# Reordering the routing work of a two-expert feed-forward stage: scatters, number tables and transposes moved on four engines

## The chip, the cores and the metric

The kernel runs on one core of a Trainium2 chip. The core has a matrix engine (TensorE, PE in the profile, with its weight loads as PEld), a vector engine (VectorE, DVE), a scalar engine (ScalarE, ACT), a general engine (GpSimd, POOL) and SyncE (SP), which issues DMAs. The engines run side by side; each works through its own instructions in order and waits on semaphores. The metric is the device time of one execution in microseconds (us).

## The reference

Input x has 2 x 2048 = 4096 rows of 256 channels. The result is a feed-forward block, a causal attention and a second feed-forward block with the same weights:

```python
x = x + 0.5 * ffn(layernorm(x))
x = x + attn(layernorm(x))
x = x + 0.5 * ffn(layernorm(x))

def ffn(x):                                   # cut to its core
    xln = ln(x); x = x + sigmoid(xln @ Wr) * (xln @ Wv) @ Wo; state = xln @ Ws
    h = ln(x)
    conf = sigmoid([h @ conf_rwkv.T, h @ conf_trans])          # three experts
    bids = conf * capital_shares * sigmoid(h @ w_diff) + h @ W_aff
    w = argmax(bids)                                           # one winner for each row
    out_e = square(relu(h @ K[e])) @ V[e]                      # e = 0, 1
    out_2 = h @ W1 * sigmoid(state @ W2) @ W3
    return x + out_[w] * conf[w] / (conf[w] + 1e-6)
```

## The kernel before

Each feed-forward block has two parts. Part A goes through 8 groups of 512 rows: layer norm, gates, bids of the three experts, and at the end of a group a scatter of its rows to a table in HBM that is sorted by winner (`routed_rows`). Part B goes through 18 slots: 16 of 256 sorted rows, and two of 128. A slot gathers its rows, applies its one expert and writes the rows back by token. Every fp32 product is made of three matmuls over high and low halves, so each operand is split: ScalarE rounds the high half, and VectorE or GpSimd subtracts it to get the low half.

The two parts overlap. Slots 0 to 7 (`EARLY_SLOTS` = 8) are filled from the first five groups (`KNOWN`), so part B begins while groups 6 and 7 (the last, `last` = 7) still lack bids, winners, ranks and scatters. That rest is woven by hand into the instruction lists of slots 0 to 6. From slot 8 on the slot numbers come from counts of all groups: VectorE works them out in `late_tiles`, `late_places`, `late_starts`, `late_regions`, `late_alone` and `late_numbers`, and the last one sets the semaphore `flag`. The gathers of slot 8 wait for it, for all scatters and for `pads` (three scatters of pad rows).

The instructions of slot j that the text names, in the order in which they depend on each other:

- K(j, 0) and K(j, 1): TensorE, 24 matmuls each, four quarters n = 0 to 3 in all. K(j, 1) reads the buffer `kx`, which `k_in(j)` on GpSimd has loaded from HBM two slots ahead with two DMAs (L1625).
- relu(j, n): ScalarE, two activations (L1019, L1021). square(j, n), n = 0 to 2: ScalarE (L1032), the high half of the square. sq(j, n): VectorE (L1457), the full square.
- gated(j): VectorE, three instructions (L1467, L1469, L1471), then ScalarE, one cast (L1045).
- hr_lo(j, n): GpSimd (L1668), the low half of the square; n = 3 needs ScalarE's cast of gated(j).
- V(j): TensorE, 48 matmuls, waits for hr_lo(j, 3). orow(j): VectorE. send(j): GpSimd, two indirect DMAs (L1675) that write the rows back.
- sT(j), shi(j), slo(j): the transposed rows of slot j on TensorE, and their halves on ScalarE and VectorE.

VectorE's sq has two buffers, so sq(j, 2) waits for hr_lo(j, 0), and the last instruction of gated(j) for hr_lo(j, 1). A GpSimd slot before is: hr_lo 0, 1, 2; a drain (the sequencer waits until the engine is empty); k_in(j+2), which first reads the expert's number from memory; hr_lo 3; send(j-1); and in slots 2 to 5 then a piece of scatter (two indirect DMAs of L1602), in slot 5 also the pads (L1609). TensorE's order is K(j), sT(j+1), V(j-1).

Of the last groups the text names T2 (transpose of the normed rows), h_hi and h_lo (their halves), bids (TensorE, needs h_lo), gates (VectorE, picks the winners), prefix (TensorE, needs gates) and rank (VectorE, needs prefix).

Of the kernel before, what the change touches and what calls it, by code (L numbers as in the profile page):

```python
# [27 lines left out]
GT = 4  # L28
# [643 lines left out]
def ffn_b_tensor(pe, b, f, s):  # L672
# [30 lines left out]
    slot.sT(5, 0)  # L703
    slot.sT(5, 1)
    slot.V(3)
    r.prefix(last)
    for j in range(5, NSLOT):
# [280 lines left out]
def ffn_b_scalar(act, b, f, s):  # L988
    r, last = routing_scalar(act, b, f), NG - 1
# [12 lines left out]
    def relu(j, n):  # L1002
# [4 lines left out]
        if j == EARLY_SLOTS:  # L1007
            act.wait_ge(f["flag"], 1)
        if j and n == 0:
            act.wait_ge(f["hrhi"], 4 * j - 1)  # L1010
        if j == 1 and n == 3:
            act.wait_ge(f["hrhi"], 4 * j + 2)
        if 4 * j + n >= 2:
# [45 lines left out]
    square(0, 2)  # L1059
    relu(0, 3)  # L1060
    relu(1, 0)
    r.h_hi(last - 1)
    gated(0)
    square(1, 0)
    relu(1, 1)
    square(1, 1)
    relu(1, 2)
    sigm(1)
# [373 lines left out]
def ffn_b_vector(dve, b, f, r, s):  # L1442
# [54 lines left out]
    sq(0, 2)  # L1497
    gated(0)
    r.h_lo(last - 1)
    sq(1, 0)  # L1500
    sq(1, 1)
# [8 lines left out]
    for j in range(2, NSLOT):  # L1510
# [147 lines left out]
def ffn_b_gpsimd(pool, b, f, dst, tail, s=None):  # L1658
# [797 lines left out]
```

## Time and profile before

| | us |
|---|---|
| Median of 3 runs (1028.60 to 1031.29) | 1029.66 |
| The profiled execution | 1028.60 |
| Its span, first to last instruction | 1026.9 |
| PE busy (88%) | 903.2 |
| DVE busy (72%) | 734.4 |
| ACT busy (57%) | 589.6 |
| POOL busy (54%) | 555.0 |

The granted TensorE clock was 0.951 of full speed over the span. The profiled execution is 1.7 us longer than its span, and 1.1 us under the median. Part B of the first block lies at 164 to 410 us, that of the second at 776 to 1024 us. The page's waits say which engine stood idle before which instruction and who released it; on an engine that is not the bottleneck such idle time costs nothing.

### The profile page before, as it was taken

To read this page: it belongs to the slowest core of one execution; us is meant where nothing else is said; L and a number is where in the kernel's file an instruction comes from. 1 tells how busy PE (TensorE), PEld (TensorE's weight loads), DVE (VectorE), ACT (ScalarE), POOL (GpSimd) and SP (SyncE) were. 2 spreads that over 40 slices of the span, in tenths; PEclk is the share of its full clock that TensorE was granted. 3 is DMA by queue.
4 is the path that set the end of the run, shared out by engine and by line. 5 is a ranking of instruction groups with operands and counts; after the bars stand their busy time and mean duration, and the time that the engine had idled before them with its cause. 6 is when DMAs were issued, how large, how long until landed. Compare 5 with 4: busy or idle time off the path is not lost.

```text
span 1026.9 us, 20303 instructions
## 1 busy us (share of the span) xinstructions
PE 903.2 (88%) x6490; PEld 834.6 (81%) x6490; DVE 734.4 (72%) x1871; ACT 589.6 (57%) x1279; POOL 555.0 (54%) x656
## 2 busy tenths in 40 slices
PE   7988767979899999789998899888878988899997
PEld 6776647978899999678887688666758878899997
DVE  4679988769866664467676577679987769766663
ACT  3767736644566654355653655777656554555663
POOL 3446666866777775551122001256765775777774
PEclk8988888989999999899999999999988999999999
DMA  7314157454665542310211122303246463755541
GB/s 264 124 64 184 63 181 221 147 170 171 195 215 184 166 145 73 94 58 10 63 63 42 42 64 71 113 22 130 112 145 206 145 212 128 239 168 166 165 153 66
DMA packets 72975, 134.58 MB, mean 131 GB/s; under 512 B 7422, under 2 KB 54398, under 8 KB 72704
## 3 DMA queue, kind: packets, MB, share of 16 engines
q0 software_dynamic: 19232, 73.75, 21.4%
q1 hardware_dynamic: 53632, 59.42, 17.8%
q8 instruction: 62, 1.02, 0.4%
q14 instruction: 49, 0.40, 0.1%
HBM read 89.81 MB, written 44.64 MB: 131 GB/s over the span
## 4 chain that ended last, share of the span: by engine, by line
PE 28%; DVE 17%; ACT 5%; issue 4%; POOL 3%; DMA 2%; SPq 0%; DVEq 0%; POOLq 0%; another core or an unknown queue 0%; ACTq 0%
PE bank L431 17%; PE banks4to L431 4%; PE banks4to L1996 3%; DVE pT_lo L2286 2%; ACT p L2156 1%; PE bank L2008 1%; DVE chunk_max L2276 1%; POOL attn_x L2384 1%; PE banks4to L766 1%; DVE relu_squared L1457 1%; POOL routed_rows L1602 1%; DMA routed_rows<-out_rows,row_index 1%; DVE bn_parts L1358 1%; ACT pT_hi L2165 1%; DVE state_gate L1469 1%
## 5 line engine op out<-in xcount | busy, mean ns | idle before, releaser
L1668 POOL TENSOR_TENSOR hr_lo<-relu_squared,hr_hi 128x512 fp32r<-128x512 f32 (+1 forms) x144 | 179.5, 1259 | 64.5 <-DVE relu_squared L1457 51.3
L431 PE MATMUL bank<-v_hi,hr_hi 128*128 x544 | 156.2, 287 | 9.4 <-POOL hr_lo L1668 8.8
L431 PE MATMUL bank<-v_lo,hr_hi 128*128 x544 | 153.4, 282 | 1.1 <-issue 1.1
L431 PE MATMUL bank<-v_hi,hr_lo 128*128 x544 | 153.5, 282 | 0.6 <-issue 0.5
L1457 DVE TENSOR_TENSOR relu_squared<-relu 128x512 f32<-128x512 f32 (+1 forms) x108 | 102.0, 959 | 36.8 <-ACT relu L1019 20.7
L431 PEld LDWEIGHTS bank<-v_hi,hr_hi 128*128 128x128 f32 x544 | 103.4, 190 | 10.3 <-issue 10.2
L1045 ACT CAST hr_hi<-relu_squared 128x512 fp32r<-128x512 f32 (+1 forms) x36 | 21.5, 596 | 147.2 <-DVE relu_squared L1471 147.2
L431 PEld LDWEIGHTS bank<-v_hi,hr_lo 128*128 128x128 f32 x544 | 103.4, 190 | 1.6 <-issue 1.5
L1448 DVE TENSOR_TENSOR slot_zT_lo<-banks4to,slot_zT_hi 128x512 fp32r<-128x512 f32 (+1 forms) x68 | 42.0, 655 | 87.6 <-ACT slot_zT_hi L999 80.4
L431 PEld LDWEIGHTS bank<-v_lo,hr_hi 128*128 128x128 f32 x544 | 103.2, 190 | 1.0 <-issue 0.9
L1602 POOL DMA_INDIRECT routed_rows<-out_rows,row_index x64 | 66.3, 1036 | 48.8 <-DVE row_index L1201 32.6
L1019 ACT ACTIVATE relu<-bank,slot_k_bias,slot_relu 128x256 f32<-128x256 f32 (+1 forms) x144 | 71.4, 546 | 31.4 <-PE bank L431 16.2
L1564 POOL TENSOR_SCALAR rsqrt_work<-mean_var 128x4 f32<-128x4 f32 x16 | 5.5, 343 | 147.2 <-DVE mean_var L1116 147.0
L431 PE MATMUL bank<-slot_zT_hi,kx_hi 128*128 128x256 f32 (+1 forms) x288 | 82.9, 288 | 0.0
L431 PE MATMUL bank<-slot_zT_hi,kx_lo 128*128 128x256 f32 (+1 forms) x288 | 82.3, 286 | 0.0
L431 PE MATMUL bank<-slot_zT_lo,kx_hi 128*128 128x256 f32 (+1 forms) x288 | 81.9, 284 | 0.0
L2156 ACT ACTIVATE p<-banks4to,minus_row_max 128x512 f32<-128x512 f32 (+2 forms) x80 | 49.7, 628 | 35.3 <-DVE minus_row_max L2279 28.7
L1032 ACT ACTIVATE hr_hi<-relu 128x512 fp32r<-128x512 f32 (+1 forms) x108 | 66.1, 612 | 5.6 <-POOL out_rows L1592 3.4
L2165 ACT CAST pT_hi<-bank 128x512 fp32r<-128x512 f32 (+1 forms) x72 | 39.2, 564 | 39.9 <-PE bank L2008 39.3
L2286 DVE TENSOR_TENSOR pT_lo<-bank,pT_hi 128x512 fp32r<-128x512 f32 (+1 forms) x72 | 47.0, 658 | 18.9 <-ACT pT_hi L2165 18.4
L431 PE MATMUL bank<-zT_hi,w_hi 128*128 128x512 f32 x96 | 43.4, 452 | 17.0 <-DVE r_gate L1338 14.1
L1469 DVE SCALAR_TENSOR_TENSOR state_gate<-relu,slot_relu,state_gate 128x512 f32<-128x512 f32 (+1 forms) x36 | 55.6, 1544 | 1.3
(334 smaller groups left out, 3148.7 us busy)
## 6 DMA issues: line engine op xcount, KB each, us to landing
kx_hi<-first_product_halves POOLq DMA_DIRECT2D x36, 512.0 KB
kx_lo<-first_product_halves POOLq DMA_DIRECT2D x36, 512.0 KB
slot_z<-routed_rows SPq DMA_DIRECT2D x60, 256.0 KB
slot_row<-routed_rows SPq DMA_DIRECT2D x30, 258.0 KB
attn_x<-x_after_ffn SPq DMA_DIRECT2D x16, 256.0 KB, 2.9
attn_out<-x_after_ffn SPq DMA_DIRECT2D x16, 256.0 KB, 2.7
x_after_attention<-attn_out SPq DMA_DIRECT2D x16, 256.0 KB, 2.1
x_rows<-x_after_attention SPq DMA_DIRECT2D x8, 512.0 KB, 4.5
```

The lines of the kernel that those rows point to most:

```text
L431: mm = pe.matmul(outv, w(pw), m(pm), start=(n_first and k == 0), stop=(n_last and k == 2))
L1019: last = act.activation(b.r[n % 2][:, h, 0:m], raw, ACT.Relu, bias=b.kb[:, j, at:at + 1], scale=b.fl[:, j:j + 1])
L1032: act.activation(b.hr[j % 2][0][:, 2 * q:2 * q + 2, 0:m], b.r[n % 2][:, :, 0:m], ACT.Square).then_inc(f["hrhi"], 1)
L1448: dve.tensor_tensor(b.sh[j % 2][1][:, part, :, 0:n], slot_bank(b, j, part).rearrange("p (c n) -> p c n", c=CC)[:, :, 0:n], b.sh[j % 2][0][ ...
L1457: dve.tensor_tensor(b.sq[n % 2][:, :, 0:width(j)], one, one, ALU.mult).then_inc(f["sq"], 1)
L1469: r.link(dve.scalar_tensor_tensor(gate, one, b.fl[:, j:j + 1], gate, ALU.mult, ALU.max))
L1602: pool.indirect_dma_start(routed, bass.IndirectOffsetOnAxis(b.posi[g % 2][:, t:t + 1].bitcast(U32), 0), b.rows[g % 2][:, t, :], None).then ...
L1668: pool.tensor_tensor(b.hr[j % 2][1][:, 2 * q:2 * q + 2, 0:m], b.sq[n % 2][:, :, 0:m], b.hr[j % 2][0][:, 2 * q:2 * q + 2, 0:m].bitcast(F32) ...
L1996: mm = pe.matmul(out[:, at:at + n], b.kq[pw][:, q, 0, t * P:(t + 1) * P], part, start=(k == 0 and i == 0 and not last), stop=(k == 2), ski ...
L2156: act.activation(b.p[s % 2][t][:, c * KEYS:c * KEYS + w], bank(("S", s, t, c))[:, 0:w], ACT.Exp, bias=b.nbias[:, s % 2, t:t + 1], accum_ou ...
L2165: act.copy(b.pT[m % 2][0][:, 0:w], b.bank(m % 2)[:, 0:w]).then_inc(a["pthi"], 1)
L2286: dve.tensor_tensor(b.pT[m % 2][1][:, 0:w], b.bank(m % 2)[:, 0:w], b.pT[m % 2][0][:, 0:w].bitcast(F32), ALU.subtract).then_inc(a["ptlo"], 1)
```

## The change

In part B of both blocks:

- GpSimd: the scatters and pads move from the end of a slot to between hr_lo 1 and hr_lo 2 of a later slot (those of group 6 from slots 2 and 3 to 3 and 4, those of group 7 from slots 4 and 5 all to slot 5, the pads from 5 to 6). hr_lo(j, 3) moves ahead of the drain and of k_in(j+2), in every slot from 2 on.
- VectorE: sq(1, 0) before h_lo of group 6; rank of group 7 before orow(3); `late_starts` behind orow(4); `late_alone` from the end of slot 5 to slot 6.
- ScalarE: the cast gated(0) before relu(1, 0), and h_hi of group 6 behind square(1, 1). relu(j, 0) waits for `hrhi` in slot 2 alone, and relu(1, 3) no longer.
- TensorE: prefix of group 7 before V(3) instead of behind it.

```diff
--- before.py
+++ after.py
@@ -702,8 +702,8 @@
     slot.K(4, 1)
     slot.sT(5, 0)
     slot.sT(5, 1)
+    r.prefix(last)
     slot.V(3)
-    r.prefix(last)
     for j in range(5, NSLOT):
         slot.K(j, 0)
         slot.K(j, 1)
@@ -1006,10 +1006,8 @@
             act.wait_ge(f["early"], 1)
         if j == EARLY_SLOTS:
             act.wait_ge(f["flag"], 1)
-        if j and n == 0:
+        if j == 2 and n == 0:
             act.wait_ge(f["hrhi"], 4 * j - 1)
-        if j == 1 and n == 3:
-            act.wait_ge(f["hrhi"], 4 * j + 2)
         if 4 * j + n >= 2:
             act.wait_ge(f["sq"], 4 * j + n - 1)
         for h in range(2):
@@ -1058,12 +1056,12 @@
     sigm(0)
     square(0, 2)
     relu(0, 3)
+    gated(0)
     relu(1, 0)
-    r.h_hi(last - 1)
-    gated(0)
     square(1, 0)
     relu(1, 1)
     square(1, 1)
+    r.h_hi(last - 1)
     relu(1, 2)
     sigm(1)
     relu(1, 3)
@@ -1496,8 +1494,8 @@
     r.rank(last - 2)
     sq(0, 2)
     gated(0)
+    sq(1, 0)
     r.h_lo(last - 1)
-    sq(1, 0)
     sq(1, 1)
     slo(2, 0)
     slo(2, 1)
@@ -1517,6 +1515,7 @@
         elif j == 5:
             r.late_places()
         elif j == 6:
+            r.late_alone()
             r.late_numbers()
         if j + 1 < NSLOT:
             slo(j + 1, 0)
@@ -1529,17 +1528,15 @@
             r.rank(last - 1)
         elif j == 4:
             r.win(last)
-        elif j == 5:
-            r.late_starts()
+            r.rank(last)
         orow(j - 1)
         if j == 3:
             r.bid_sum(last)
         elif j == 4:
-            r.rank(last)
             r.late_tiles()
         elif j == 5:
+            r.late_starts()
             r.late_regions()
-            r.late_alone()
         if s and 0 <= j - EARLY_SLOTS - 2 < A_ITEMS:
             split_lo(dve, attention_plan(b), j - EARLY_SLOTS - 2, j - EARLY_SLOTS - 1, s.a_hi, s.a_lo)
     orow(NSLOT - 1)
@@ -1694,18 +1691,20 @@
     for j in range(2, NSLOT):
         hrlo(j, 0)
         hrlo(j, 1)
+        if j == 3:
+            tail.scatter(last - 1, range(0, 2))
+        elif j == 4:
+            tail.scatter(last - 1, range(2, GT))
+        elif j == 5:
+            tail.scatter(last)
+        elif j == 6:
+            tail.pads()
         hrlo(j, 2)
+        hrlo(j, 3)
         pool.drain()
         if j + 2 < NSLOT:
             tail.k_in(j + 2)
-        hrlo(j, 3)
         send(j - 1)
-        if j in (2, 3):
-            tail.scatter(last - 1, range(2 * j - 4, 2 * j - 2))
-        elif j in (4, 5):
-            tail.scatter(last, range(2 * j - 8, 2 * j - 6))
-        if j == 5:
-            tail.pads()
     send(NSLOT - 1)
     pool.wait_ge(f["o_out"][0], 16 * (ST * PAIRS // 2 + 1))
     pool.wait_ge(f["o_out"][1], 16 * (ST * PAIRS // 2 + 1))
```

GpSimd, slot 3 of the first block. `hr_lo` with `relu_squared_95` just ahead of the sends is hr_lo(3, 3), the DMAs of `kx` are k_in(5). Before, from hr_lo(3, 2):

```order
L1668 TENSOR_TENSOR hr_lo<-relu_squared_94,hr_hi 128x512 [waits f_sq,f_hrhi]
L1621 TENSOR_LOAD slot_numbers
L1621 ISA x2
L1625 ISA [waits f_Ks]
L1625 DMA kx_hi<-first_product_halves 128x1024
L1625 ISA
L1625 DMA kx_lo<-first_product_halves 128x1024
L1668 TENSOR_TENSOR hr_lo<-relu_squared_95,hr_hi 128x512 [waits f_sq,f_hrhi]
L1675 DMA x_after_ffn<-slot_out_97,token_index 4096x256 [waits f_orow]
L1675 DMA x_after_ffn<-slot_out_97,token_index 4096x256
L1602 DMA routed_rows<-out_rows_72,row_index 12800x770 [waits f_rowz,f_posr,f_res,f_z2]
L1602 DMA routed_rows<-out_rows_72,row_index 12800x770
```

After, from the scatter's first half:

```order
L1599 DMA routed_rows<-out_rows_72,row_index 12800x770 [waits f_rowz,f_posr,f_res,f_z2]
L1599 DMA routed_rows<-out_rows_72,row_index 12800x770
L1665 TENSOR_TENSOR hr_lo<-relu_squared_94,hr_hi 128x512 [waits f_sq,f_hrhi]
L1665 TENSOR_TENSOR hr_lo<-relu_squared_95,hr_hi 128x512 [waits f_sq,f_hrhi]
L1618 TENSOR_LOAD slot_numbers
L1618 ISA x2
L1622 ISA [waits f_Ks]
L1622 DMA kx_hi<-first_product_halves 128x1024
L1622 ISA
L1622 DMA kx_lo<-first_product_halves 128x1024
L1672 DMA x_after_ffn<-slot_out_97,token_index 4096x256 [waits f_orow]
L1672 DMA x_after_ffn<-slot_out_97,token_index 4096x256
```

The scatter stands two subtractions ahead of k_in instead of behind the sends, and both subtractions now stand ahead of the load of the slot's number. The drain, which these lists do not show, stands ahead of TENSOR_LOAD in both.

ScalarE, from the last relu of slot 0 in the first block (`hT_hi` is h_hi of group 6, `hr_hi` from `relu_squared_95` the cast gated(0)). Before:

```order
L1019 ACTIVATE relu_92<-bank,slot_k_bias,slot_relu 128x256 [waits f_sq,f_hrhi,f_Ks]
L1019 ACTIVATE relu_92<-bank,slot_k_bias,slot_relu 128x256
L865 CAST hT_hi<-banks4to 128x512 [waits f_T2,f_bid]
L865 CAST hT_hi<-bank 128x512 [waits f_T2]
L1045 CAST hr_hi<-relu_squared_95 128x512 [waits f_sq]
L1032 ACTIVATE hr_hi<-relu_92 128x512 [waits f_relu]
L1019 ACTIVATE relu_93<-banks4to,slot_k_bias,slot_relu 128x256 [waits f_sq,f_Ks]
L1019 ACTIVATE relu_93<-banks4to,slot_k_bias,slot_relu 128x256
L1032 ACTIVATE hr_hi<-relu_93 128x512 [waits f_relu]
```

After:

```order
L1043 CAST hr_hi<-relu_squared_95 128x512 [waits f_sq]
L1017 ACTIVATE relu_92<-bank,slot_k_bias,slot_relu 128x256 [waits f_sq,f_Ks]
L1017 ACTIVATE relu_92<-bank,slot_k_bias,slot_relu 128x256
L1030 ACTIVATE hr_hi<-relu_92 128x512 [waits f_relu]
L1017 ACTIVATE relu_93<-banks4to,slot_k_bias,slot_relu 128x256 [waits f_sq,f_Ks]
L1017 ACTIVATE relu_93<-banks4to,slot_k_bias,slot_relu 128x256
L1030 ACTIVATE hr_hi<-relu_93 128x512 [waits f_relu]
L865 CAST hT_hi<-banks4to 128x512 [waits f_T2,f_bid]
L865 CAST hT_hi<-bank 128x512 [waits f_T2]
```

h_hi moved behind both squares, and the cast ahead of relu(1, 0).

TensorE, around prefix of group 7 in the first block (`winner_bf` are its operands, L818 reads the slot's row of V for V(3), L794 the expert of K(5, 0)). Before:

```order
L431 MATMUL bank<-v_hi,hr_lo 128x256
L431 MATMUL bank<-v_lo,hr_hi 128x256
L530 MATMUL banks4to<-winner_bf,tri_sb 128x12 [waits f_e]
L531 MATMUL banks4to<-winner_bf,tri_sb 128x12
L532 MATMUL banks4to<-winner_bf,tri_sb 128x3
L794 TENSOR_LOAD slot_numbers
```

After:

```order
L530 MATMUL banks4to<-winner_bf,tri_sb 128x12 [waits f_e]
L531 MATMUL banks4to<-winner_bf,tri_sb 128x12
L532 MATMUL banks4to<-winner_bf,tri_sb 128x3
L818 TENSOR_LOAD slot_numbers [waits f_orow,f_hrlo]
L818 ISA x2
```

prefix moved from behind the 48 matmuls of V(3) to ahead of them; the wait for `e`, which gates sets, now stands ahead of V(3).

## Rows read from the trace of the kernel before

**Rows 1.** Two stretches by engine (PE, PEld, DVE, ACT, POOL busy, clock, DMA).
```profile
188.58:286.47 97.89, 84.44 (x650) 82.08 (x649) 77.89 (x199) 50.59 (x106) 67.45 (x65) 0.93 0.54 178
...
286.47:372.74 86.27, 86.27 (x730) 86.27 (x729) 57.24 (x83) 54.26 (x117) 62.48 (x57) 1.00 0.54 171
```

**Rows 2.** Timeline of POOL, slots 7 and 8: start, length, instruction, idle before.
```profile
282.71 2.56 POOL L1668 TENSOR_TENSOR hr_lo<-relu_squared,hr_hi 128x512 fp32r<-128x512 f32 x2
286.35 1.40 POOL L1668 TENSOR_TENSOR hr_lo<-relu_squared,hr_hi 128x512 fp32r<-128x512 f32 x1 [1.09 <-DVE relu_squared L1457]
289.40 0.58 POOL L1625 DMA_DIRECT2D kx_hi<-first_product_halves  x1 [1.65 <-issue]
...
290.59 1.30 POOL L1668 TENSOR_TENSOR hr_lo<-relu_squared,hr_hi 128x512 fp32r<-128x512 f32 x1
292.07 1.32 POOL L1675 DMA_INDIRECT x_after_ffn<-slot_out,token_index  x1 [0.18 <-issue]
...
294.72 2.56 POOL L1668 TENSOR_TENSOR hr_lo<-relu_squared,hr_hi 128x512 fp32r<-128x512 f32 x2
```

**Rows 3.** Timeline of POOL, slot 1 to slot 2.
```profile
194.18 2.50 POOL L1668 TENSOR_TENSOR hr_lo<-relu_squared,hr_hi 128x512 fp32r<-128x512 f32 x2 [0.83 <-ACT hr_hi L1032]
199.21 0.62 POOL L1625 DMA_DIRECT2D kx_hi<-first_product_halves  x1 [2.53 <-issue]
...
200.71 1.05 POOL L1675 DMA_INDIRECT x_after_ffn<-slot_out,token_index  x1 [0.30 <-issue]
202.07 1.01 POOL L1675 DMA_INDIRECT x_after_ffn<-slot_out,token_index  x1 [0.30 <-issue]
203.10 1.30 POOL L1668 TENSOR_TENSOR hr_lo<-relu_squared,hr_hi 128x512 fp32r<-128x512 f32 x1
```

**Rows 4.** Timeline of POOL, DVE and ACT, slot 6.
```profile
270.68 2.52 POOL L1668 TENSOR_TENSOR hr_lo<-relu_squared,hr_hi 128x512 fp32r<-128x512 f32 x2
...
272.06 1.69 DVE L1457 TENSOR_TENSOR relu_squared<-relu 128x512 f32<-128x512 f32 x1 [1.20 <-POOL hr_lo L1668]
...
273.89 1.38 POOL L1668 TENSOR_TENSOR hr_lo<-relu_squared,hr_hi 128x512 fp32r<-128x512 f32 x1 [0.70 <-DVE relu_squared L1457]
...
274.18 1.64 DVE L1469 SCALAR_TENSOR_TENSOR state_gate<-relu,slot_relu,state_gate 128x512 f32<-128x512 f32 x1
...
276.58 0.62 ACT L1045 CAST hr_hi<-relu_squared 128x512 fp32r<-128x512 f32 x1 [6.56 <-DVE relu_squared L1471]
```

**Rows 5.** Timeline of POOL, hr_lo(6, 3), and PE, start of V(6), V(15), V(17).
```profile
278.59 1.28 POOL L1668 TENSOR_TENSOR hr_lo<-relu_squared,hr_hi 128x512 fp32r<-128x512 f32 x1
...
280.68 0.38 PE L431 MATMUL bank<-v_hi,hr_hi 128*128 x1 [0.99 <-POOL hr_lo L1668]
...
390.32 0.36 PE L431 MATMUL bank<-v_hi,hr_hi 128*128 x1
...
405.96 0.38 PE L431 MATMUL bank<-v_hi,hr_hi 128*128 x1 [1.52 <-POOL hr_lo L1668]
```

**Rows 6.** Timeline of POOL, first subtraction of slot 17.
```profile
400.26 1.65 POOL L1668 TENSOR_TENSOR hr_lo<-relu_squared,hr_hi 128x256 fp32r<-128x256 f32 x2
```

**Rows 7.** Timeline of ACT, DVE and PE, transposed halves and bids.
```profile
178.75 0.62 ACT L1045 CAST hr_hi<-relu_squared 128x512 fp32r<-128x512 f32 x1
...
210.19 0.62 ACT L1045 CAST hr_hi<-relu_squared 128x512 fp32r<-128x512 f32 x1 [7.39 <-DVE relu_squared L1471]
...
215.07 0.68 DVE L1141 TENSOR_TENSOR hT_lo<-bank,hT_hi 128x512 fp32r<-128x512 f32 x1
...
180.79 0.39 PE L518 MATMUL banks4to<-hT_hi,w_bid 128*128 128x512 f32 x1
...
789.85 0.69 DVE L1471 TENSOR_TENSOR relu_squared<-relu,state_gate 128x512 f32<-128x512 f32 x1
...
794.09 0.39 PE L518 MATMUL banks4to<-hT_hi,w_bid 128*128 128x512 f32 x1
```

**Rows 8.** Timeline of DVE, last cast of the last group's winners.
```profile
236.77 0.16 DVE L1178 CAST winner_bf<-winner_counts 128x3 bf16<-128x3 f32 x1
```

## The prediction

> **What bounds the kernel now.** I read the page first, then the waits of TensorE, then the stretches and timelines of part B. TensorE is busy 88% of the span, and the chain that ended last runs over its matmuls, so a stall of TensorE in part B moves the end one for one: after the block the next phase needs all its rows. Part B has two regimes. In slots 8 to 14 TensorE never stands: 86.27 us of 86.27 busy, 12.32 us per slot, full clock [rows 1]. In slots 2 to 7 it takes 97.89 us, of which it is busy 84.44, at clock 0.93 [rows 1]; six slots at 12.32 would take 73.9. Of the 24 us more, 13.5 are idle and the rest is the last groups' own matmuls and the lower clock; the change works on that loss. But GpSimd is nearly as long: from hr_lo(7, 0) at 282.71 to hr_lo(8, 0) at 294.72 are 12.01 us, with no idle time behind its sends [rows 2]. It is 0.3 us a slot from being the bound, and the change edits its order in every slot from 2 on.
>
> **The change part by part.**
>
> *hr_lo(j, 3) ahead of drain and k_in, slots 2 to 15.* Before, drain and number load (1.65 us idle ahead of the first kx DMA) and the two kx DMAs (289.40 to 290.59: 1.19 us) run while ScalarE and VectorE finish gated(j); hr_lo(j, 3) comes right behind [rows 2]. After, hr_lo(j, 3) waits for gated(j), and all this comes behind it, ahead of the sends and of hr_lo(j+1, 0). From hr_lo(j, 3) to hr_lo(j+1, 0) it then takes 1.30 + 1.65 + 1.19 + 0.18 + 2.65 (sends, 292.07 to 294.72) = 6.97 us [rows 2]. Slot 1 already has the new order: its second subtraction starts 1.25 into 194.18 + 2.50, at 195.43, and hr_lo(2, 0) at 203.10, 7.67 us, of which the idle time ahead of kx is 2.53 [rows 3]; with 1.65 in its place, as behind a subtraction that stands alone, 6.79. I take 6.8.
>
> From hr_lo(j, 0) to hr_lo(j, 3) there is a chain over three engines, and slot 6 shows it with hr_lo 0 and 1 back to back, as they will be behind the sends: hr_lo(6, 0) at 270.68, sq(6, 2) started at 272.06 but took 1.69, and ended 0.55 behind hr_lo(6, 1) (273.20): it was held until that one was through; then L1469 took 1.64 beside hr_lo(6, 2), and ScalarE's cast ended at 277.20 [rows 4]. That is 6.52, and 6.6 with the start of hr_lo 3. The sum is a loop of 6.8 + 6.6 = 13.4 us per slot that goes round without TensorE, against 12.32: 1.1 us per slot. I time GpSimd from start to start of its instructions. The Trainium skill (Perfetto Trace Analysis, GPSIMD Engine Instruction) asks for just that, since the recorded spans there don't add up; by the spans the loop would be 0.1 longer.
>
> With h the start of hr_lo(7, 0), hr_lo(15, 0) is at h + 8 x 13.4 = h + 107.2. V(j) starts 0.8 behind the end of hr_lo(j, 3) where it waits for it (278.59 + 1.3 to 280.68) [rows 5], so V(15) at h + 107.2 + 6.6 + 1.3 + 0.8 = h + 115.9. With h as before, 398.6 against 390.32 [rows 5]: 8.3 us, less than 8 x 1.1 + 2 since V had slack over GpSimd. Tail: hr_lo(16, 0) at h + 120.6; in a half slot hr_lo 3 starts 4.1 behind hr_lo 0 (400.26, and 405.96 less 0.9 and 0.7) [rows 5, 6]; 0.7 for it, 0.6 for drain and gap, 2.6 for send(15), which stood ahead of the last wait before; hr_lo(17, 0) at h + 128.6, with h as before 411.3 instead of 400.26 [rows 6]. The block ends 11.0 later. Ends: 0 if V keeps its slack in every slot, 13 at 6.97 a slot.
>
> *Scatters between hr_lo 1 and hr_lo 2.* An indirect DMA costs 1.36 start to start [rows 3]. There GpSimd waits for sq(j, 2) anyway, and L1469 is free of hr_lo 2. A slot with two: 2.5 + 2.7 + 2.5 (the subtractions in pairs) + 2.5 (idle) + 1.5 (199.21 to 200.71) + 2.4 (sends) = 14.2 [rows 2, 3]. Four in slot 5: 16.9. Three pads in slot 6: 15.5. With slot 2 at 13.4, slots 2 to 6 are at least 74.2, against 203.10 to 282.71 = 79.6 before [rows 2, 3]. On top come waits for VectorE (gates, rank and, in slot 6, the number tables ahead of slo(7)): between 0 and the whole 5.4; I take 2.4. Gain 3.0.
>
> *h_hi of group 6 behind square(1, 1).* In slot 3 exactly this row of work stands between the cast gated (210.19) and the end of h_lo (215.75): 5.56 us [rows 7]. From 178.75 it gives 184.3, and bids started at 180.79: TensorE stands 3.5 us with sT(2), V(0) and bidT queued behind. VectorE needs bidT before gated(1), and the subtractions of slot 1 and all of slot 2 follow. In the second block gated can be cast from 790.6 (789.85 + 0.69), h_lo ends at 796.2 and bids were at 794.09: 2.1 us [rows 7]. The rest of slot 1 has waits of its own that cover a part; I let 2.6 and 1.4 through to hr_lo(2, 0). Ends: 0, and 5 with the clock lowered behind the stall.
>
> *prefix before V(3).* gates ended at 236.93 [rows 8], some 3.5 us behind the start of V(3) before. hr_lo(4, 0) comes earlier against it now, so I expect 1 to 2.5 us of stall on TensorE with V(3) and K(5, 0) queued behind. It is hidden at the end as long as GpSimd is the bound (V(3) isn't needed until send(3)); without that cover up to 2.5 per block.
>
> *rank of group 7 earlier, late_starts and late_alone later.* Same instructions, on VectorE; they are in the 2.4 above. pads a slot later delay the gather of slot 8 by some 2 us past its old time, which TensorE meets with V(6) waiting behind it; the loop of GpSimd doesn't pass there. Ends 0 and 3. *Waits for hrhi removed:* ScalarE waits there for its own earlier instruction, long done; 0, at most 0.05 a slot on an engine with idle time in each slot [rows 4].
>
> **Sum.** First block: h moves by 2.6 - 3.0 = -0.4, the end by 11.0 - 0.4 = 10.6. Second: 1.4 - 3.0 = -1.6, so 9.4. Together 20.0 us on the profiled execution's 1028.6 = 1048.6; it lies 1.1 under the median of the runs shown, so 1049.7.
>
> **Rivals.**
>
> *VectorE gets in between the subtractions.* If sq(j, 2) ran at once behind hr_lo(j, 0) instead of behind hr_lo(j, 1), the loop would be shorter by the time it was held in slot 6, 272.06 to 273.20, less a little, say 1.0, 12.4, and TensorE would stay the bound; what is left is the tail, 2.6 per block, less 2.0 for h, so about 1033. For it: sq(6, 2) was started 0.1 behind the release. Against it: hr_lo(6, 1) had started by then, and sq(6, 2) ended behind it [rows 4]. The Trainium skill (SBUF — State Buffer, SBUF: two separate sides) calls the port pair of the two engines an exclusive lock that goes to whoever starts first; by that rule, the trace agrees. 8%.
>
> *The drain is cheap behind hr_lo 3 (faster).* The 1.65 us are drain plus number load, and I can't tell from the rows whether they run from the end of the subtraction or also need VectorE to be quiet. If they shrink to 0.2, the loop is 11.95, TensorE stays the bound at 12.32, and what counts is the early part: in slots 2 to 6 the chain falls by another 8, of which TensorE's own work lets about 4 through per block. 1029.7 - 2 x (4 + 1) = 1020. Decided at a loop under 12.32. Against it: 2.53 in slot 1, where hr_lo 3 stands ahead of the drain [rows 3]. 12%.
>
> *More than the loop.* kx is now issued 2.95 us behind the start of hr_lo(j, 3), and K(j+2, 1) wants it 10.9 behind it (V 2.1, its 5.8, K 3.0); before there were 12 us and more. If the load takes longer, or the clock falls in the new stalls of 1.1 us (V(6) behind 0.99 ran on [rows 5], slots 2 to 7 have 0.93 on average [rows 1]), a slot costs 1.5 more: 1029.7 + 20 + 2 x 5 = 1060. 10%.
>
> **How the numbers follow.** Forecast 70%, own range 1041 to 1057 (the loop between 13.2 and 13.6, h between -3 and +3 per block). A measurement of this kernel tells 0.3%, 3 us, from no change. Faster by more: 0.13. Within: 0.07. Slower: 0.80, the forecast, the third rival and half of the first. Range 1033 to 1058: it reaches down to the first rival and leaves out the 12% below it and half of the 10% above.
>
> **What would show it.** Slots 8 to 14 at 13.4 us each instead of 12.32, GpSimd's idle time of about 1.65 between hr_lo(j, 3) and kx, sq(j, 2) at 1.7 in each slot, and TensorE waiting about 1.1 us for hr_lo ahead of each V. Bids of group 6 waiting 2 to 3.5 us for h_lo. hr_lo(7, 0) within 3 us of 282.7. The prediction is wrong if slots 8 to 14 stay at 12.32; then the early part alone decides.

## The result and the profile after

The changed kernel takes 1071.95 us (median of 4 runs, 1071.44 to 1075.52); the kernel before took 1030.47 in the same comparison. The ratio is 1.041 (95% interval 1.037 to 1.044): 42 us slower, where 20 were forecast; it is also 14 us above the top of the forecast range (1058). The profiled execution took 1073.81 us, 1.9 above the median; its span is 1072.1 at a mean clock of 0.930.

The page's first part, busy time of each engine (share of the span):

```profile
PE 925.1 (86%) x6490; PEld 853.0 (80%) x6490; DVE 738.3 (69%) x1871; ACT 587.5 (55%) x1279; POOL 545.9 (51%) x656
```

The two stretches that answer to [rows 1], from K(2, 0) to K(8, 0) and from there to K(15, 0), same columns:

```profile
196.01:296.47 100.46, 84.80 (x649) 83.23 (x648) 76.78 (x197) 50.32 (x106) 61.74 (x59) 0.90 0.54 174
296.47:389.85 93.38, 88.20 (x730) 86.53 (x729) 57.65 (x81) 54.26 (x117) 58.38 (x55) 1.00 0.53 155
```

In the second stretch TensorE, which never stood before, now idles 5.2 us in 93.38. It first lives on its lead over GpSimd: K(9, 0) follows K(8, 0) by 12.3 us as before, K(10, 0) comes 12.7 behind that, and from there on the steps are 13.5 to 14.0. The clock is full, so this is a wait and not a slow engine. The timeline of GpSimd in slots 8 and 9 shows the wait (start, length, instruction, idle before), against [rows 2]:

```profile
306.97 2.55 POOL L1665 TENSOR_TENSOR hr_lo<-relu_squared,hr_hi 128x512 fp32r<-128x512 f32 x2
310.23 1.39 POOL L1665 TENSOR_TENSOR hr_lo<-relu_squared,hr_hi 128x512 fp32r<-128x512 f32 x1 [0.70 <-DVE relu_squared L1455]
313.63 1.28 POOL L1665 TENSOR_TENSOR hr_lo<-relu_squared,hr_hi 128x512 fp32r<-128x512 f32 x1 [2.01 <-ACT hr_hi L1043]
316.55 0.58 POOL L1622 DMA_DIRECT2D kx_hi<-first_product_halves  x1 [1.64 <-issue]
...
318.03 1.05 POOL L1672 DMA_INDIRECT x_after_ffn<-slot_out,token_index  x1 [0.30 <-issue]
...
320.40 2.55 POOL L1665 TENSOR_TENSOR hr_lo<-relu_squared,hr_hi 128x512 fp32r<-128x512 f32 x2
```

From hr_lo(8, 0) to hr_lo(8, 3) are 6.66 us, from there to hr_lo(9, 0) 6.77: a loop of 13.43, with 2.01 us of waiting for ScalarE's cast and then 1.64 of drain and load, one behind the other. The starts of hr_lo(7, 0) and hr_lo(15, 0) are 108.6 us apart, 96.7 before:

```profile
293.52 1.32 POOL L1665 TENSOR_TENSOR hr_lo<-relu_squared,hr_hi 128x512 fp32r<-128x512 f32 x1
...
402.15 1.30 POOL L1665 TENSOR_TENSOR hr_lo<-relu_squared,hr_hi 128x512 fp32r<-128x512 f32 x1
```

But hr_lo(7, 0) itself comes at 293.52 instead of 282.71 [rows 2]. Rows of TensorE's timeline, bids of group 6 and prefix with V(3) behind it, show where the early slots lose time:

```profile
186.53 0.51 PE L518 MATMUL banks4to<-hT_hi,w_bid 128*128 128x512 f32 x1 [1.93 <-DVE hT_lo L1139]
...
242.06 0.18 PE L530 MATMUL banks4to<-winner_bf,tri_sb 128*128 128x12 bf16 x1 [3.48 <-DVE winner_bf L1176]
243.21 0.58 PE L431 MATMUL bank<-v_hi,hr_hi 128*128 x1 [0.92 <-issue]
```

The whole of V(3) behind that stall against V(8), both 48 matmuls of V (PE busy, clock, DMA share, GB/s; the first holds two more records):

```profile
243.21:251.83 8.62, 8.62 (x50) 0.65 0.14 56
...
315.71:321.50 5.79, 5.79 (x48) 1.00 0.89 254
```

The granted clock is 0.65 in it, in part of it the lower of the two levels, and V(3) takes 2.8 us more. Below, the length of slot j is the time from the start of hr_lo(j, 0) to that of hr_lo(j+1, 0). Slots 4 and 6 take 18.3 and 18.4 us (17.2 and 12.0 before), and VectorE's timeline in them has two very long instructions:

```profile
237.17 3.12 DVE L1161 TENSOR_TENSOR expert_bids<-expert_bids,bid_rows 128x12 f32<-128x12 f32 x1
...
274.50 3.21 DVE L1307 TENSOR_TENSOR table_work_slots<-table_work_slots 128x11 f32<-128x11 f32 x1
```

Each works on 11 or 12 elements a lane; their neighbours take 0.17 us. Beside the first runs a pair of subtractions, hr_lo(4, 0) and (4, 1), beside the second the pair of slot 6 (275.14 to 277.67):

```profile
237.74 2.51 POOL L1665 TENSOR_TENSOR hr_lo<-relu_squared,hr_hi 128x512 fp32r<-128x512 f32 x2
```

VectorE's instruction ends when the pair is over (237.17 + 3.12 = 240.29 against 240.25), not between the two, although its record starts 0.57 us ahead of the pair's. The gates are held as long in the kernel before (3.13 us), so this alone doesn't lengthen slot 4; in slot 6 it holds the number tables, ahead of slo(7).

### The profile page after: what moved, and what is told of

The parts are those of the page before. It is cut to its first block, busy times and chain, and to the rows that moved or that the text cites. A ratio compares the mean times of both kernels' runs of the same rounds, so it can differ in the third digit from the quotient of the medians.

```text
span 1072.1 us, 20295 instructions
## 1 busy us (share of the span) xinstructions
PE 925.1 (86%) x6490; PEld 853.0 (80%) x6490; DVE 738.3 (69%) x1871; ACT 587.5 (55%) x1279; POOL 545.9 (51%) x656
## 4 chain that ended last, share of the span: by engine, by line
PE 19%; DVE 19%; issue 8%; POOL 5%; ACT 5%; DMA 2%; POOLq 2%; SPq 0%; DVEq 0%; ACTq 0%
PE bank L431 10%; PE banks4to L1995 3%; PE banks4to L431 2%; DVE state_gate L1467 2%; PE bank L2007 2%; DVE pT_lo L2285 1%; ACT p L2155 1%; POOL out_x L1672 1%; POOLq L1704 1%; DVE chunk_max L2275 1%; POOL attn_x L2383 1%; POOL hr_lo L1665 1%; DVE relu_squared L1469 1%; DMA kx_lo<-first_product_halves 1%; ACT pT_hi L2164 1%
## 5 line engine op out<-in xcount | busy, mean ns | idle before, releaser
L431 PE MATMUL bank<-v_hi,hr_hi 128*128 x544 | 161.2, 296 | 22.5 <-POOL hr_lo L1665 19.3
L431 PE MATMUL bank<-v_hi,hr_lo 128*128 x544 | 157.6, 290 | 0.0
L431 PE MATMUL bank<-v_lo,hr_hi 128*128 x544 | 157.3, 289 | 0.0
L431 PEld LDWEIGHTS bank<-v_hi,hr_hi 128*128 128x128 f32 x544 | 108.1, 199 | 27.1 <-issue 27.0
L431 PEld LDWEIGHTS bank<-v_hi,hr_lo 128*128 128x128 f32 x544 | 108.0, 199 | 0.1
L431 PEld LDWEIGHTS bank<-v_lo,hr_hi 128*128 128x128 f32 x544 | 107.6, 198 | 0.0
L1446 DVE TENSOR_TENSOR slot_zT_lo<-banks4to,slot_zT_hi 128x512 fp32r<-128x512 f32 (+1 forms) x68 | 42.0, 655 | 85.8 <-ACT slot_zT_hi L999 79.3
L431 PEld LDWEIGHTS bank<-slot_zT_hi,kx_hi 128*128 128x128 f32 x288 | 56.7, 197 | 2.3 <-DMA kx_lo<-first_product_halves 2.3
```

The source lines that it names most:

```text
L431: mm = pe.matmul(outv, w(pw), m(pm), start=(n_first and k == 0), stop=(n_last and k == 2))
L1446: dve.tensor_tensor(b.sh[j % 2][1][:, part, :, 0:n], slot_bank(b, j, part).rearrange("p (c n) -> p c n", c=CC)[:, :, 0:n], b.sh[j % 2][0][ ...
```

## The experiments

A profiled execution can lie 5 us off its median. The first K(0, 0) started between 161.3 and 167.6 us in the 18 profiles (the two kernels and the runs below), over the same code. Part B varies too at its start: from K(0, 0) to hr_lo(2, 0) the 13 profiles that have the first slots in the old order took 37.2 to 42.7 us (mean of both blocks 39.3), the 5 that have them in the new order 40.1 to 43.5 (mean 42.2). So totals are compared by the ratio of timed runs (us are the ratio's excess times 1030.4), and parts by distances inside part B.

**1. hr_lo 3 alone.**

```diff
-        pool.drain()
-        if j + 2 < NSLOT: tail.k_in(j + 2)
         hrlo(j, 3)
+        pool.drain()
+        if j + 2 < NSLOT: tail.k_in(j + 2)
         send(j - 1)
```

> Edit: the kernel before, with hr_lo(j, 3) ahead of the drain and k_in in slots 2 to 17, and nothing else. Theory (a loop of GpSimd, VectorE and ScalarE of 13.4 us goes round without TensorE): slots 8 to 14 at 13.4 us instead of 12.32, as in the changed kernel (13.43), about 11 us per block from slot 7 on, 22 together; slots 2 to 7, where it costs 1.1 us too wherever GpSimd is the bound, up to 3 us more per block: 1050 to 1058. Rival (the loop is 13.4 only because of what the other edits did ahead of it): slots 8 to 14 stay at 12.3 and the time stays within 3 us of 1030.

1069.21 us, ratio 1.038 (1.035 to 1.041), +39. The loop is confirmed: hr_lo(7, 0) to hr_lo(15, 0) takes 109.2 and 108.1 us, each step 13.4 to 14.1. The early slots were a miss: slots 2 to 6 take 85.9 instead of 79.6 us (17.1, 16.5, 18.2, 20.3, 13.9), 6.3 per block where at most 3 were expected.

**2. The changed kernel without it.**

```diff
-        hrlo(j, 3)
         pool.drain()
         if j + 2 < NSLOT: tail.k_in(j + 2)
+        hrlo(j, 3)
```

> Edit: the changed kernel with hr_lo(j, 3) put back behind k_in in every slot; scatters, pads, prefix, the first slots and the number tables stay as changed. Theory (the loop costs 11 per block, and the rest of the 41 us, some 19, comes from the early slots and their clock): 1072 - 22 = 1050, slots 8 to 14 at 12.3, slots 2 to 7 still at 80 to 84 us. Rival (the early slots are slow because hr_lo 3 stands ahead of k_in there as well): slots 2 to 7 fall back to 80 and less, and the time is within 5 us of 1030.

1046.19 us, ratio 1.015 (1.011 to 1.019), +15. The rest of the change costs 15 us without hr_lo 3 (the expectation said some 19). Slots 2 to 6 take 81.3; slots 7 to 14, with 97.6, are near before's 96.7.

**3 and 4. Prefix, put back in the changed kernel, and alone in the kernel before.** The diff is that of run 4; run 3 is its reverse.

```diff
+    r.prefix(last)
     slot.V(3)
-    r.prefix(last)
```

> Edit: the changed kernel with prefix of the last group behind V(3) again. Theory 1 (prefix waits 4.5 us for the gates with V(3) and K(5, 0) queued behind it, and V(3) then runs at the lower clock, 8.6 instead of 5.9 us; slot 5 of GpSimd waits for it): the stretch hr_lo(4, 0) to hr_lo(5, 0) falls from 18.3 by 4 to 6 us, so 1072 - 10 = 1062. Theory 2 (it is hidden, GpSimd is the bound, as predicted): 1072 within 3.

1065.67 us, ratio 1.036 (1.032 to 1.040), 4 below the changed kernel by ratio, 6 by medians. Slots 4 and 5 fall from 18.3 + 19.1 to 17.0 + 17.6 us.

> Edit: the kernel before, with prefix of the last group ahead of V(3), and nothing else. Putting it back in the changed kernel gave 1072 to 1065.7, 1.3 and 1.5 us per block in the slots 4 and 5 and the rest in stretches that the edit doesn't touch. Theory (a stall of 2 to 4 us of TensorE with K(5, 0) behind, of which slots 4 and 5 pass on 2.5 to 3): 1030 + 5 to 6 = 1035 to 1036. Rival (in the order of before TensorE's slack over GpSimd covers it, as was predicted): 1030 within 2.

1038.68 us, ratio 1.0078 (1.0049 to 1.0108), +8.0. In its trace TensorE waits for the gates, and V(3) starts behind:

```profile
239.24 0.18 PE L530 MATMUL banks4to<-winner_bf,tri_sb 128*128 128x12 bf16 x1 [3.39 <-DVE winner_bf L1178]
240.12 0.38 PE L431 MATMUL bank<-v_hi,hr_hi 128*128 x1 [0.65 <-issue]
```

Slot 4 grows from 17.2 to 19.9 and 19.6 us. So prefix was not hidden, with either order of GpSimd: K(5, 0) is queued behind V(3), and the relus of slot 5 and hr_lo(5, 0) follow from it.

**5 and 6. The order of the first slots on ScalarE and VectorE, put back and alone.**

```diff
+    gated(0)
     relu(1, 0)
-    r.h_hi(last - 1)
-    gated(0)
     square(1, 0)
     relu(1, 1)
     square(1, 1)
+    r.h_hi(last - 1)
```

This is ScalarE's part of the diff of run 6; with it go sq(1, 0) ahead of h_lo and the waits for `hrhi`. Run 5 is the reverse.

> Edit: the changed kernel with the first two slots of ScalarE and VectorE as before (gated(0) behind h_hi of group 6, h_lo ahead of sq(1, 0), and the waits for hrhi). Theory (bids wait 2 to 3.5 us for h_lo, most of which reaches slot 2): hr_lo(2, 0) 2 to 3 us earlier against K(0, 0), 1072 - 4 = 1068. Rival (the stall also lowers the clock for the slots behind, V(0) took 6.9 instead of 5.9 us): 1072 - 8 = 1064 or less. Third: hidden by slot 1's other waits, 1072 within 3.

1063.47 us, ratio 1.033 (1.030 to 1.037), 8 below the changed kernel. From K(0, 0) to hr_lo(2, 0) it takes 40.1 and 39.8 us instead of 42.3 and 41.7. In these two profiles that accounts for 4.1, and slots 2 to 6 for another 1.4.

> Edit: the kernel before with the changed order of ScalarE and VectorE in slots 0 and 1 (gated(0) first, h_hi of group 6 behind square(1, 1), sq(1, 0) ahead of h_lo, waits for hrhi removed), and nothing else. Theory (bids wait 2 to 3.5 us for h_lo; in the changed kernel the first slots took 3.6 and 1.9 us longer): 1030 + 4 to 6 = 1035, all of it ahead of hr_lo(2, 0). Rival (also a lower clock behind it, as the 8.5 us in the changed kernel suggest): 1039.

1037.40 us, ratio 1.0072 (1.0048 to 1.0096), +7.4. bids wait 0.95 us in the first block, and hr_lo(2, 0) comes 3.7 later against K(0, 0). In the second block they wait 3.43, and hr_lo(2, 0) comes only 0.2 later, the end of the block 1.3. So the cost doesn't follow the stall block by block: one profile of each kernel can't resolve it, since this stretch alone varies by more (see above). The means over all profiles, 42.2 against 39.3, give 2.9 us per block, 5.8 of the 7.4; where the rest lies isn't settled.

**7. The moved scatters and pads alone**, hr_lo 3 behind k_in.

```diff
         hrlo(j, 1)
+        if j == 3: tail.scatter(last - 1, range(0, 2))
+        elif j == 4: tail.scatter(last - 1, range(2, GT))
+        elif j == 5: tail.scatter(last)
+        elif j == 6: tail.pads()
         hrlo(j, 2)
...
         send(j - 1)
-        if j in (2, 3): tail.scatter(last - 1, range(2 * j - 4, 2 * j - 2))
-        elif j in (4, 5): tail.scatter(last, range(2 * j - 8, 2 * j - 6))
-        if j == 5: tail.pads()
```

> Edit: the kernel before, with the scatters and pads between hr_lo 1 and hr_lo 2 of later slots as in the changed kernel; hr_lo(j, 3) stays behind k_in. In the changed kernel with hr_lo 3 put back the slots 2 to 6 took 12.7, 15.3, 18.0, 17.6, 17.7 (before: 15.4, 14.2, 17.2, 20.8, 12.0). Theory (slots 4 and 6 are held there by VectorE and by prefix, which this kernel leaves as they were): slots 2 to 6 at 12.7, 15.3, 17.0, 17.6, 15.5 = 78.1 against 79.6, so 1030 - 3 = 1027. Rival (the four scatters and pads only move, slots 4 and 6 keep 17 to 18): 1033.

1038.42 us, ratio 1.0066 (1.0043 to 1.0089), +6.8: slower, against my theory. Slots 2 to 5 did get shorter (12.7, 15.2, 15.9, 18.9 = 62.8 with the hundredths, against 67.6), but slots 6, 7 and 8 took 16.4, 13.7 and 12.8. TensorE stood for the gather of slot 8:

```profile
282.86 1.97 PE L766 MATMUL banks4to<-ident_sb,slot_z 128*128 128x128 f32 x8 [2.72 <-DMA slot_z<-routed_rows]
```

**8. The same with the pads at the end of slot 5, as before.**

```diff
-        elif j == 6: tail.pads()
...
         send(j - 1)
+        if j == 5: tail.pads()
```

> Edit: the kernel before with the moved scatters, but the pads at the end of slot 5 as before. With the pads in slot 6 it took 1038.4: the pads ended at 273.4 instead of 270.7 us, the transposes sT(8) started at 282.9 instead of 278.7, and K(8, 0) at 291.0 instead of 286.5. Theory (the gather of slot 8 waits for the pads, and TensorE for the gather): pads end at 269 to 270, sT(8) back at 278 to 279, 3 to 4 us per block come back, 1031, and 1028 if the 5 us that slots 2 to 5 gained reach the end. Rival (slots 6 to 8 are late because of VectorE's number tables, which haven't moved): 1038.

1031.04 us, ratio 1.0015 (0.9999 to 1.0031). The pads start at 263.33 instead of 269.78 us, and the transposes need no wait:

```profile
278.86 1.03 PE L766 MATMUL banks4to<-ident_sb,slot_z 128*128 128x128 f32 x8
```

So the later pads were most of the cost of run 7 (5.3 of 6.8 us by ratio). The 5 us that slots 2 to 5 had gained don't reach the end: slots 5 and 6 take 21.6 and 13.8 us here.

**9. Both edits of GpSimd**, the diffs of runs 1 and 7 together.

> Edit: the kernel before with both of GpSimd's edits, hr_lo(j, 3) ahead of k_in and the moved scatters. Alone they gave 1069 (+39) and 1038 (+6 to 7). Theory (the moved scatters fill GpSimd's wait for VectorE, which is worth more where GpSimd is the bound of every slot: slots 2 and 3 take 17.1 and 16.5 with hr_lo 3 alone, 14.6 and 13.7 in the changed kernel): slots 2 to 6 at 80 to 81 instead of 86, 1069 - 2 x 5 = 1059. Rival (the costs simply add): 1075.

1058.07 us, ratio 1.026 (1.025 to 1.028), +27.0, where the single costs add to 39.3 + 6.8 = 46.1. Slots 2 to 6 take 14.5, 13.6, 16.9, 17.4, 17.4 = 79.9 us instead of 85.9: two scatter DMAs fit into a wait, once GpSimd is the bound.

**10. VectorE's rank and number tables put back in the changed kernel.**

```diff
         elif j == 6:
-            r.late_alone()
             r.late_numbers()
...
-            r.late_starts()
             r.late_regions()
+            r.late_alone()
```

(late_starts back ahead of orow(4), rank back behind orow(3)).

> Edit: the changed kernel with rank of the last group, late_starts and late_alone where they were on VectorE. Theory (slot 6 takes 18.4 instead of 15.5 because late_alone and late_numbers, 7.5 us beside two subtractions, stand ahead of slo(7) and so of K(7, 0)): slot 6 near 15.5 to 16, up to 1 us given back in slot 5: 1072 - 2 x 2 = 1068. Rival (VectorE has the same work wherever it stands, and is the bound of slots 4 to 6 together): the sum of slots 4 to 6 stays at 55.8, 1072 within 3.

1070.19 us, ratio 1.038 (1.034 to 1.042). Slot 6 falls from 18.4 to 17.4 us, slots 4 and 5 stay at 18.3 and 19.0; 1 us per block in the trace, not told from nothing by the times. The tables' place matters little; the 15.5 of the theory wasn't reached.

**11. hr_lo 3 alone, without the drain.**

```diff
         hrlo(j, 3)
-        pool.drain()
         if j + 2 < NSLOT: tail.k_in(j + 2)
```

> Edit: the kernel before with hr_lo(j, 3) ahead of k_in, as in the run that gave 1069, and without the drain in slots 2 to 17. In slot 0, where no drain stands ahead of k_in(2), its DMAs start 0.2 us behind the subtraction. Theory (the loop of 13.4 holds 1.65 us of drain and number load between hr_lo(j, 3) and kx): 1.65 falls to 0.2 to 0.4, the loop to 12.0 to 12.2, TensorE is the bound again in slots 8 to 14 (12.3 each): 1069 - 2 x (9 + 5) = 1041. Rival 1 (the 1.65 us are the load of the number, and stay): 1069 within 3. Rival 2 (the time goes into a longer wait of the DMAs or of the sends behind): slots 8 to 14 between 12.8 and 13.4.

1039.92 us, ratio 1.0075 (1.0046 to 1.0103), 31.5 us below run 1 by ratio and 29 by medians. GpSimd's timeline, with kx right behind the subtraction:

```profile
292.29 1.29 POOL L1668 TENSOR_TENSOR hr_lo<-relu_squared,hr_hi 128x512 fp32r<-128x512 f32 x1 [2.00 <-ACT hr_hi L1045]
293.52 0.58 POOL L1625 DMA_DIRECT2D kx_hi<-first_product_halves  x1
```

GpSimd goes round in 12.1 us, and TensorE, at 12.33 a slot, is the bound again. So the 1.65 us come from the drain. But they aren't all spent in it. The records of GpSimd's sequencer, which the timeline leaves out (times in ns, first and last start in us), show slot 8 of the changed kernel first and this kernel's slot 7 behind it:

```profile
L1704 POOLq DRAIN  x1: 1724/1724/1724, 313.6 to 313.6; - x1
L1618 POOLq TENSOR_LOAD <-slot_numbers x1: 285/285/285, 315.3 to 315.3; - x1
...
L1621 POOLq TENSOR_LOAD <-slot_numbers x1: 287/287/287, 292.3 to 292.3; - x1
```

With the drain the sequencer waits from 313.6 to 315.3, 0.4 us past the end of the subtraction (313.63 + 1.28); only then does it load the number and prepare kx, which starts at 316.55, 1.2 later. Without the drain it does the same 1.2 us of work (292.3 to 293.52) while the subtraction runs. The drain's own share is thus about 0.4 us, and the larger share is the load that can't run ahead behind it. A kernel with the load ahead of the drain, which would separate the two by time, wasn't run.

**12. The kernel before, without the drain.**

```diff
         hrlo(j, 2)
-        pool.drain()
         if j + 2 < NSLOT: tail.k_in(j + 2)
         hrlo(j, 3)
```

> Edit: the kernel before without the drain of slots 2 to 17; hr_lo(j, 3) stays behind k_in. With the drain gone kx starts 0.2 us instead of 1.65 behind hr_lo(j, 2), its two DMAs take 1.19, so GpSimd would be free for hr_lo(j, 3) 0.1 us ahead of the end of ScalarE's cast instead of 0.9 behind it. Theory (drain and load are partly hidden there): 0.8 us a slot where GpSimd is the bound, slots 2 to 6, none in slots 8 to 14, where TensorE stays at 12.3: 1031 - 2 x 3 to 4 = 1024. Rival (slots 2 to 6 are held by VectorE and TensorE): 1031 within 2.

1037.58 us, ratio 1.0055 (1.0034 to 1.0076): slower, against both. Part B is as long as before (246.3 + 245.3 us against 244.7 + 245.9), but the program ends 8.1 us behind the last send instead of 2.1:

```profile
1026.02 0.97 POOL L1675 DMA_INDIRECT out_x<-slot_out,token_index  x1 [3.68 <-DVE slot_out L1481]
```

That row ends at 1026.99, the span at 1035.1. GpSimd's own drain at the end of the program takes 6.2 us in this trace, and 0.2 in the kernel before:

```profile
L67 POOLq DRAIN  x1: 6187/6187/6187, 1028.7 to 1028.7; - x1
...
L67 POOLq DRAIN  x1: 207/207/207, 1026.5 to 1026.5; - x1
```

Its drain behind the first block does the same (L315, 6.19 instead of 0.21 us). The kernels of runs 11 and 13 show the same 6 us at the end. So with the drain go 31.5 us of run 1's 39, and 37.5 without this tail.

**13. k_in between hr_lo 0 and hr_lo 1, no drain.**

```diff
         hrlo(j, 0)
+        if j + 2 < NSLOT: tail.k_in(j + 2)
         hrlo(j, 1)
         hrlo(j, 2)
-        pool.drain()
-        if j + 2 < NSLOT: tail.k_in(j + 2)
         hrlo(j, 3)
```

> Edit: the kernel before, without the drain of slots 2 to 17, k_in(j+2) between hr_lo(j, 0) and hr_lo(j, 1), and hr_lo(j, 3) right behind hr_lo(j, 2). It tests what holds sq(j, 2) at 1.7 us: if it is the subtraction beside it, sq(j, 2) falls to 0.7, since GpSimd then issues DMAs for 1.4 us. A slot is then bounded by hr_lo 0 (1.3), k_in (1.4), hr_lo 1 (1.3), VectorE's and ScalarE's end of gated (1.4), hr_lo 3 (1.3) and the sends (3.0) = 9.7 to 10.5 us, TensorE at 12.3 stays the bound in slots 8 to 14, and the early slots gain at least as much as without the drain alone: 1020 to 1026. Rival (sq(j, 2) is slow by itself, or the DMA instructions hold VectorE too): sq(j, 2) stays at 1.7, and the time at that of the run without the drain.

1041.45 us, ratio 1.010 (1.008 to 1.012). sq(9, 2) takes 0.73 us instead of the 1.70 of run 1 and of the changed kernel, but it starts only when slo(10) ends, at 299.94, near the end of hr_lo(9, 1): no proof of what holds it, and the next subtraction is 4.4 us behind hr_lo(9, 0), 3.3 in the other order. Nothing is gained.

**14. The drain where GpSimd waits anyway.**

```diff
         hrlo(j, 2)
         pool.drain()
+        hrlo(j, 3)
         if j + 2 < NSLOT: tail.k_in(j + 2)
-        hrlo(j, 3)
```

> Edit: hr_lo(j, 3) ahead of k_in, as in the run that gave 1069, but the drain stays between hr_lo(j, 2) and hr_lo(j, 3), where GpSimd waits 2.0 us for ScalarE's cast. Theory (the 1.65 us ahead of kx are nearly all drain, and the drain is free where the engine waits anyway): kx starts 0.2 to 0.4 behind hr_lo(j, 3), slots 8 to 14 at 12.1 to 12.3, the last drain of the program takes 0.2 again instead of 6.2: 1040 - 6 = 1034. Rival 1 (the number load can only start once the engine is empty, whoever asks): the idle time ahead of kx stays at 1.65, slots at 13.4, 1069. Rival 2 (a fixed 0.5 us of load stays): slots at 12.5, 1040.

1033.81 us, ratio 1.0026 (1.0007 to 1.0045), +2.7, against +39 with the drain one line further down. The subtraction still waits 2.01 us for ScalarE, the drain lies inside that, the number is loaded while the subtraction runs, and kx follows at once:

```profile
295.55 1.29 POOL L1668 TENSOR_TENSOR hr_lo<-relu_squared,hr_hi 128x512 fp32r<-128x512 f32 x1 [2.01 <-ACT hr_hi L1045]
296.78 0.58 POOL L1625 DMA_DIRECT2D kx_hi<-first_product_halves  x1
```

**15. The diffs of runs 14 and 8 together.**

> Edit: the kernel before with hr_lo(j, 3) ahead of k_in, the drain between hr_lo(j, 2) and hr_lo(j, 3), the moved scatters, and the pads at the end of slot 5. Theory (the hidden drain makes the GpSimd slot as short as before, the moved scatters fill waits): as the run with the pads in slot 5 alone or up to 3 us better, 1026 to 1031. Rival (each of them gains only slack that TensorE or VectorE takes back): within 3 us of 1031. Third (hr_lo(j, 3) of the last slots stands ahead of the sends and delays the end): 1034.

1030.00 us, ratio 0.9997 (0.9983 to 1.0011): no version beat the kernel before. The time lies in the theory's range and in the rival's, so it doesn't tell them apart; slots 2 to 6, at 79.2 and 79.3 us, are as long as before.

**16. Scatters between hr_lo 0 and hr_lo 1** in the kernel of run 9.

```diff
         hrlo(j, 0)
+        if j == 3: tail.scatter(last - 1, range(0, 2))
...
         hrlo(j, 1)
-        if j == 3: tail.scatter(last - 1, range(0, 2))
...
         hrlo(j, 2)
```

> Edit: both of GpSimd's edits as in the run that gave 1058, with the scatters and pads of slots 3 to 6 between hr_lo(j, 0) and hr_lo(j, 1) instead of between 1 and 2. There L1163 took 3.17 us and L1278 3.22 us on VectorE, each beside a pair of subtractions, and the gates, slo and sq(j, 2) stood behind. Theory (VectorE is held for the whole pair; with DMA issues between the two it gets in after one): L1163 and L1278 fall by about 1.2 us, slots 4 to 6 by 1 us each: 1058 - 2 x 3 = 1052. Rival (hr_lo(j, 1), which the last instruction of gated(j) waits for, is later by the scatters, and that takes it back): 1058 within 3, or slower in slot 5, where four scatters stand between.

1065.03 us, ratio 1.033 (1.030 to 1.036), 7 us slower than run 9. The mechanism shows (L1163 of group 7 runs outside of any subtraction):

```profile
236.30 0.17 DVE L1163 TENSOR_TENSOR expert_bids<-expert_bids,bid_rows 128x12 f32<-128x12 f32 x1
```

but the scan L1173 now takes 1.92 us beside hr_lo(4, 1), and slots 3 and 4 take 15.5 and 18.4 us instead of 13.6 and 16.9. The theory of a gain fell.

## Why the prediction was right in direction and wrong in size

The sum was 20.0 us, and the measured time lies above the range that was given. Inside part B the profiled execution is 41.1 longer (from K(0, 0) to the last V 266.7 and 265.0 us against 244.7 and 245.9), and 4.1 of its span's 45.2 lie in code that the change doesn't touch. By the terms, first and second block:

| from, to | forecast | after | what the runs show |
|---|---|---|---|
| K(0, 0) to hr_lo(2, 0) | +2.6, +1.4 | +3.6, +1.9 | runs 5, 6: the new order of slots 0 and 1; +2.9 each by the means of all profiles |
| hr_lo(2, 0) to hr_lo(7, 0) | -3.0, -3.0 | +4.4, +4.4 | runs 3, 9, 10 |
| hr_lo(7, 0) to hr_lo(15, 0) | +10.5, +10.8 | +11.9, +11.6 | runs 1, 11, 14: the drain |
| hr_lo(15, 0) to the last V | +0.5, +0.2 | +2.1, +1.3 | first block: lower clock in V(17); second: open |

In the first block V(17) waited 4.17 us, and its 25 matmuls then took 4.63 us instead of 3.09 at a mean granted clock of 0.63 instead of 1.00:

```profile
429.21 0.38 PE L431 MATMUL bank<-v_hi,hr_hi 128*128 x1 [4.17 <-POOL hr_lo L1665]
```

*The loop was right.* Slots 8 to 14 at 13.4 to 14.1, made of 6.8 and 6.6 us, the idle time of 1.65 ahead of kx and TensorE waiting for hr_lo (5.2 us in five waits, V(10) to V(14)) are all in the trace. The few slots above 13.4 are the 1.4 and 0.8 us by which the term fell short. The rival of a cheap drain fell in the changed order. Where the drain is away its loop came true (12.1 against 11.95, TensorE the bound), but not its time: it said 1020, and run 11 took 1039.92, with slots 2 to 6 at 80.7 and 82.0 us. The rival of VectorE in between fell: sq(j, 2) takes 1.70 in slots 7 to 15 of the changed kernel. In slots 2 to 6, where the prediction expected 1.7 too, it takes 0.69, so there the order in time isn't that of the loop.

*The term for waits in slots 2 to 6 failed.* This is the step that carries most of the miss. I counted GpSimd's chain slot by slot, 74.2 us, and put one lump of 2.4 on it for VectorE, inside bounds of 0 to 5.4. With GpSimd's edits alone (run 9) it is 79.9 - 74.2 = 5.7, above the upper bound: the slots that GpSimd's chain doesn't set stood at 16.9 (slot 4, chain 14.2), 17.4 (slot 6, chain 15.5) and 14.5 (slot 2, chain 13.4). In slot 4 the gates have an instruction of 3.17 us there, in slot 6 the number tables stand ahead of slo(7); that these set the two slots is argued from the order of the rows and not shown, since in run 16 the gates' instruction fell to 0.17 us and slot 4 grew all the same. A lump over five slots hid that the second chain had to be followed slot by slot.

*"Hidden as long as GpSimd is the bound" failed for prefix.* The stall was forecast at 1 to 2.5 us; it is 3.48 plus 0.92 until V(3) starts, and V(3) takes 2.8 longer at the lower clock. I named K(5, 0) as queued behind it, but took the cover from V(3)'s consumer alone, send(3); GpSimd's next slot starts from K(5, 0). In run 4, where V(3) started 4.04 us late, it took 7.5 us at a clock of 0.77, against 5.9 at full clock before. Undoing it gives 3.0 us per block back in slots 2 to 6, and alone it costs 8.0 us in all.

*The late h_hi was in its bounds*, and somewhat dearer: alone the new order of slots 0 and 1 costs 7.4 instead of 4.0. That it does so by the stall is only in part shown (run 6). The stall was not 3.5 and 2.1 but 1.93 in the first block of the changed kernel, where K(1, 1) itself ended later, and 3.45 in the second.

*Late tables:* about 1 us per block in slot 6 (run 10), which the lump should have held. So in slots 2 to 6 the miss of 7.4 per block is 3.3 for GpSimd's edits (79.9 against 76.6), 3.0 for prefix and 1.1 for the tables; twice that is 14.8 of the 21.1 that the sum lacked inside part B, and the rest is 1.0 and 0.5 in the first slots, 1.4 and 0.8 in the loop and 1.6 and 1.1 at the block's end. The split is rough: run 5 gave 0.8 and 0.6 back in slots 2 to 6 as well, so these costs overlap a little.

Two of the prediction's own sums are slightly off: its slot with two scatters adds up to 14.1 and not 14.2, and the parts that it names for "slower" to 0.84 and not 0.80. Neither changes the forecast.

The timed costs add up as well: 27.0 (run 9) + 8.0 + 7.4 = 42.4, against 42.0 measured. Each has an interval of 1.5 to 3 us to either side, and prefix undone in the changed kernel gives back 4 by ratio and not 8, so that they meet within 0.4 us is luck. The only strong interaction is inside GpSimd's own order: hr_lo 3 and the scatters together cost 19 us less than one by one.

## What to carry to other kernels

A drain is free where its engine waits anyway. Where it stands behind the last wait of a loop, every turn pays for it, and for the loads behind it that its sequencer could otherwise do ahead: one line of order was worth 37 us here (runs 1 and 14, by ratio). When a wait is moved ahead of an instruction, go down the whole queue behind it, past the first consumer that looks harmless. And where two engines are close to being the bound, write out both chains for each slot of an irregular stretch; a lump for the second one goes wrong by its whole size.

## What the hardware showed unexpectedly

- A program without drains in GpSimd's loop spends 6.2 us instead of 0.2 in the first drain behind the loop, in both blocks (run 12). What it does there, the trace doesn't say.
- A VectorE instruction of 12 elements a lane, 0.17 us alone, takes 3.1 us beside two back-to-back subtractions of GpSimd; it gets in behind the pair, not between. The Trainium skill (SBUF — State Buffer, SBUF: two separate sides) has the two engines' ports locked for a whole instruction; by that rule VectorE could have got in after the first of the two, and in this trace it didn't, though its record starts 0.57 us ahead of the first.
- After a stall of 3.5 to 4.4 us TensorE's next 48 matmuls had a mean granted clock of 0.65 and took 8.62 instead of 5.79 us, so the stall cost more than its length; forecasts from idle time alone are too low for such places.
